# Switch head of a Perceiver block: which engine reads which of four output blocks out of PSUM, and how VectorE's steps are ordered

## The chip, the cores and the metric

The kernel runs on one core of one Trainium2 chip. The metric is the device time of one launch in microseconds (us), the median of several runs. A profile of one execution is beside it.

## The reference

The reference is three residual blocks on `x` (16 x 64 x 256 floats, 1024 tokens of width 256): a cross attention to a context of 1601 rows, a causal self attention, and the "switch head", an attention with 8 heads whose value and output projections each choose 2 of 8 experts. The change is in the switch head:

```
q, k = x Wq, x Wk                     # per head, 128 wide
xv   = einsum('bsd,hedp->bshep', x, v_w)          # 8 experts, 128 wide each
v    = einsum('bshep,bshe->bhsp', xv, gate_v)     # gated sum over the experts
att  = softmax(q k^T * SCALE);  ctx = att v
weighted = ctx[:, :, :, None, :] * gate_o[..., None]
out  = einsum('bshep,hepd->bsd', weighted, o_w)   # 8 experts, 256 wide each, gated sum
x    = x + out
```

## The kernel before, in words

The launch goes through the cross attention, the self attention and the scores of the switch head, and then, as its last stage, through the value and output projections of the switch head. This stage is one block of the function `switch_head`, from line 1448 on. It works in 64 units: 8 heads (h) by 8 token tiles (t) of 128 tokens, all written out, with i = 8h + t the number of the unit. Each engine has its own instruction list in a fixed order, and semaphores count each step.

One unit of TensorE (`head` of the last part, lines 1588 to 1616) is this:

- `values` for the next unit, first half (x = 0): 6 matmuls of 512 columns into one PSUM bank, which give four experts' values;
- `context` of this unit: one fp32 matmul of 128 columns (line 1597; two records in the trace), the attention times the gated values `vh`, into `bankC`;
- `values` for the next unit, second half: 6 matmuls more;
- `outputs` of this unit: four output blocks k = 0 to 3, each of 3 matmuls of 512 columns (line 1616), that is two experts of 256 columns. The products are of the context split in a high part `cH` and a rest `cL` with the weights split in the same way.

Three banks hold the four output blocks: block k goes to `bankU[k % 3]`, so blocks 0 and 3 share a bank. Before each block TensorE waits until the bank's last content has been read: block 0 for the read of block 3 of the unit before, blocks 1 and 2 for the read of the same block of the unit before, and block 3 for the read of block 0 of this same unit.

The four blocks are read by two engines. VectorE reads blocks 0 and 2: for each of the two experts in a block one operation multiplies by the gate and adds to `x2[:, t, :]` (function `output`, line 1526, semaphore `u_step`). ScalarE reads blocks 1 and 3: for each of the two experts one operation multiplies by the gate and writes to `part` (line 1498, semaphore `part_ready`). GpSimd then adds the pair to `acc` (function `add`, line 1457, semaphore `acc_step`).

VectorE also reduces the 8 experts' values of the next unit to `vh[:, r, :]`: a first multiplication (line 1512), then seven multiply-adds (line 1515), each waiting for the one before it, since all write the same tile (semaphore `v_step`). Its order in unit i, written out by hand in `head`, is: value 0, output (block 2 of the unit before, expert 0), value 1, output (same, expert 1), value 2, output (block 0 of this unit, expert 0), value 3, output (same, expert 1), values 4 to 7. In the last head `total` (line 1567) adds a finished tile of `acc` to `x2`, two operations in each unit from t = 2 on, and the totals of the last two tiles stand at the end, before the store of the result.

ScalarE's order in a unit: copy of `bankC` to `cH` (line 1485), copy to `cf` (line 1488), the high parts of the next head's weights (`act_cut`, line 1157: one piece in most units, two in t = 4, none in t = 0), then the reads of its two output blocks. GpSimd's order: the rest `cL` = `cf` - `cH` (line 1466), `add` of the second pair of the unit before, the rests of the next head's weights (`pool_cut`, line 1162), `add` of the first pair of this unit. TensorE's `outputs` wait for `cL`.

SyncE only loads the weights of later heads (lines 1115 and 1117), more than a head ahead.

Of the kernel before, what the change touches and what calls it, by code (L numbers as in the profile page):

```python
# [18 lines left out]
B, TQ, DM = 16, 64, 256  # L19
# [14 lines left out]
FH, FE, FP = 8, 8, 128  # L34
# [729 lines left out]
def known(i, least):  # L764

    return not isinstance(i, int) or i >= least
# [353 lines left out]
def switch_head(nc, d, s, sb, sem):  # L1120
# [314 lines left out]
    def gate_of(h, t, w, e):  # L1435
        return gate[:, bass.ds(h, 1), t, w, e:e + 1].rearrange("p a e -> p (a e)")

    with nc.Block() as block:  # L1438
# [38 lines left out]
        def _(act):  # L1477
            def head(h, par, more):
                for t in range(NT):
# [10 lines left out]
                        for kind, q in PIECES[t]:  # L1490
                            act_cut(act, h + 1, 1 - par, kind, q)
                    for x in range(2):
                        k = 2 * x + 1
                        act.wait_ge(u_full, 4 * i + k + 1)
                        if known(i, 1):
                            act.wait_ge(acc_step, 2 * (i - 1) + x + 2)
                        for e in range(2):
                            act.activation(part[:, x, e, :], bankU[k % 3][:, e * DM:e * DM + DM], ACT.Copy,  # L1498
                                           scale=gate_of(h, t, 1, 2 * k + e)).then_inc(part_ready, 1)
# [3 lines left out]
        def _(v):  # L1503
# [14 lines left out]
            def output(h, t, x, e):  # L1518

                i = NT * h + t  # L1520
                if e == 0:
                    v.wait_ge(u_full, 4 * i + 2 * x + 1)

                if known(i, NT) or x or e:
                    v.wait_ge(u_step, 4 * i + 2 * x + e if x or e else 4 * (i - NT + 1))
                v.scalar_tensor_tensor(out=x2[:, t, :], in0=bankU[2 * x % 3][:, e * DM:e * DM + DM],  # L1526
                                       scalar=gate_of(h, t, 1, 4 * x + e), in1=x2[:, t, :],
                                       op0=ALU.mult, op1=ALU.add).then_inc(u_step, 1)

            def head(h, par, more):  # L1530


                for t in range(NT):
                    i = NT * h + t
                    nh, npar, nt = follower(h, par, t)
                    go = t + 1 < NT or more
                    before = known(i, 1)
                    bh, bt = (h, t - 1) if t else (h - 1, NT - 1)
                    if go:
                        value(nh, nt, 0)  # L1540
                    if before:
                        output(bh, bt, 1, 0)
                    if go:
                        value(nh, nt, 1)
                    if before:
                        output(bh, bt, 1, 1)
                    if go:
                        value(nh, nt, 2)
                    output(h, t, 0, 0)
                    if go:  # L1550
                        value(nh, nt, 3)
                    output(h, t, 0, 1)
                    if go:
                        for e in range(4, FE):
                            value(nh, nt, e)
                    if not more and t >= 2:
                        total(t - 2)

# [19 lines left out]
        def _(pe):  # L1578
# [21 lines left out]
            def outputs(h, par, t):  # L1600
# [4 lines left out]
                for k in range(4):  # L1605

                    if k == 0 and known(i, 1):
                        pe.wait_ge(part_ready, 4 * i)
                    elif k == 1 and known(i, 1):
                        pe.wait_ge(part_ready, 4 * i - 2)  # L1610
                    elif k == 2 and known(i, 1):
                        pe.wait_ge(u_step, 4 * i)
                    elif k == 3:
                        pe.wait_ge(u_step, 4 * i + 2)
                    for q, (a, b) in enumerate(((cH, oH), (cH, oL), (cL, oH))):
                        mm = pe.matmul(bankU[k % 3], a[:, t % 2, :], b[par][:, 512 * k:512 * k + 512],  # L1616
                                       start=(q == 0), stop=(q == 2))
# [112 lines left out]
```

## Time and profile before

| what | value |
|---|---|
| median of 3 runs | 1430.47 us (1429.4 to 1431.6) |
| the profiled execution: its time | 1431.22 us |
| its span in the trace | 1429.4 us |
| the stage of the 64 units (first output matmul to last) | 1046.38 to 1421.23 us |
| TensorE busy over the span | 1329.5 us (93%) |
| VectorE, ScalarE, GpSimd busy over the span | 934.2, 848.6, 634.6 us |

How to read it: times count from the span's start. PE is TensorE's matmuls, PEld its weight loads, which run beside the matmuls, DVE VectorE, ACT ScalarE, POOL GpSimd. A weight load (LDWEIGHTS) goes ahead of its matmul, and it is the load that waits on a semaphore. The idle time in brackets is that of the engine just before the instruction, with what ended it. Matmuls overlap their neighbours in the records, so that the distance of two starts tells the pace, not the length of one. `late_ps` is the whole PSUM, `x` in the names is the tile `x2`, `f_vh` is `vh`, `f_c` is `cf`.

### The profile page before, as it was taken

The numbers are of one execution on the slowest core, as the hardware profiler recorded it, in microseconds if no ns is written. First come the engines' busy times: TensorE is split into PE (matmuls) and PEld (weight loads), VectorE is DVE, ScalarE is ACT, GpSimd is POOL, SyncE is SP. The second block draws the span as 40 slices with busy tenths as digits, with TensorE's granted clock in tenths as the row PEclk, the third lists the DMA queues.
The fourth block names the chain that finished last, engine by engine and source line by source line (L and its number), as shares of the span: only waits on it lengthen the run. The fifth ranks groups of instructions, "written<-read, shape, count | busy, mean of one in ns | idle before, by whom it ended". The sixth has DMA issues, their size and how long they took to land. (4 is left out here: it accounts for less than half of the span.)

```text
span 1429.4 us, 35940 instructions
## 1 busy us (share of the span) xinstructions
PE 1329.5 (93%) x14426; PEld 1129.9 (79%) x14426; DVE 934.2 (65%) x2482; ACT 848.6 (59%) x1562; POOL 634.6 (44%) x502
## 2 busy tenths in 40 slices
PE   6889999999999999999999957758899999999997
PEld 5578988898889888888988846647677777777775
DVE  7466677667666776676677335417966676667776
ACT  4357767767677677677776736655634444444432
POOL 2624333434343434433342024322257776777764
PEclk9989999999999999999999968779999999999998
DMA  4413223323323332333231260000011101110000
GB/s 127 120 49 86 73 74 80 86 71 76 80 76 79 77 81 74 78 80 81 72 79 48 51 227 2 1 1 1 1 60 59 56 5 60 60 59 1 1 1 30
DMA packets 70293, 86.47 MB, mean 60 GB/s; under 512 B 18304, under 2 KB 56944, under 8 KB 68848
## 3 DMA queue, kind: packets, MB, share of 16 engines
q1 hardware_dynamic: 70128, 84.18, 21.1%
q8 instruction: 115, 1.88, 0.6%
q14 instruction: 50, 0.41, 0.1%
HBM read 54.78 MB, written 3.15 MB: 41 GB/s over the span
## 5 line engine op out<-in xcount | busy, mean ns | idle before, releaser
L458 ACT ACTIVATE pT<-ps,mcols 128x512 f32<-128x512 f32 (+1 forms) x416 | 309.1, 775 | 94.1 <-PE ps L391 56.6
L514 POOL TENSOR_TENSOR cL<-ctx,cH 128x512 fp32r<-128x512 f32 (+1 forms) x64 | 123.0, 1921 | 440.3 <-ACT cH L417 358.4
L470 DVE TENSOR_TENSOR kHL<-ps,kHL 64x512 fp32r<-64x512 f32 (+2 forms) x256 | 146.5, 572 | 191.1 <-ACT kHL L430 186.6
L477 DVE CUSTOM_DVE_ANT_0 ps<-ps,mneg 128x512 f32<-128x512 f32 (+1 forms) x384 | 232.0, 650 | 33.7 <-PE ps L354 31.4
L390 PE MATMUL ps<-qh,kHL 128*128 128x256 f32 (+1 forms) x832 | 218.9, 286 | 0.1
L391 PE MATMUL ps<-q,k 128*128 128x256 f32 (+1 forms) x832 | 214.5, 281 | 0.0
L1498 ACT ACTIVATE f_part<-late_ps,f_gate 128x256 f32<-128x256 f32 x256 | 107.3, 471 | 164.4 <-PE late_ps L1616 164.4
L354 PE MATMUL ps<-kHL,qh 128*128 128x512 f32 (+2 forms) x512 | 174.7, 374 | 8.7 <-issue 5.2
L1457 POOL TENSOR_TENSOR f_acc<-f_acc,f_part 128x512 f32<-128x512 f32 x128 | 165.2, 1291 | 33.5 <-ACT f_part L1498 33.5
L1515 DVE SCALAR_TENSOR_TENSOR f_vh<-late_ps,f_gate,f_vh 128x128 f32<-128x128 f32 x448 | 155.2, 346 | 7.6 <-PE late_ps L1588 0.2
L390 PEld LDWEIGHTS ps<-qh,kHL 128*128 128x128 f32 (+1 forms) x832 | 153.7, 185 | 8.1 <-ACT pT L458 1.5
L430 ACT ACTIVATE kHL<-ps 64x512 fp32r<-64x512 f32 (+2 forms) x256 | 127.5, 498 | 53.5 <-PE ps L341 49.2
L391 PEld LDWEIGHTS ps<-q,k 128*128 128x128 f32 (+1 forms) x832 | 153.3, 184 | 7.1
L1526 DVE SCALAR_TENSOR_TENSOR x<-late_ps,f_gate,x 128x256 f32<-128x256 f32 x256 | 122.3, 478 | 43.7 <-PE late_ps L1616 43.6
L348 PE MATMUL ps<-wH,cH 128*128 128x256 f32 (+1 forms) x416 | 119.0, 286 | 0.0
L348 PE MATMUL ps<-wH,cL 128*128 128x256 f32 (+1 forms) x416 | 118.3, 284 | 0.0
L348 PE MATMUL ps<-wL,cH 128*128 128x256 f32 (+1 forms) x416 | 118.2, 284 | 0.0
L354 PEld LDWEIGHTS ps<-kHL,qh 128*128 128x128 f32 x512 | 92.2, 190 | 30.4 <-DVE mx L477 11.1
L405 PE MATMUL ps<-pT,V 128*17 128x64 f32 x6656 | 114.7, 220 | 0.1
L405 PEld LDWEIGHTS ps<-pT,V 128*17 128x17 f32 x6656 | 95.2, 97 | 21.4 <-issue 15.1
L1588 PE MATMUL late_ps<-f_vH,f_xH 128*128 128x512 f32 x256 | 107.0, 418 | 3.1 <-PEq L1201 3.1
L1616 PE MATMUL late_ps<-f_oH,f_cH 128*128 128x512 f32 x256 | 108.0, 422 | 1.1 <-POOL f_cL L1466 1.1
(201 smaller groups left out, 2927.6 us busy)
## 6 DMA issues: line engine op xcount, KB each, us to landing
k<-kHL SPq DMA_DIRECT2D x192, 128.0 KB, 2.4
ctx<-in_ctxT SPq DMA_DIRECT2D x32, 512.0 KB, 4.6
vraw<-in_vw SPq DMA_DIRECT2D x8, 1024.0 KB, 5.0
oraw<-in_ow SPq DMA_DIRECT2D x8, 1024.0 KB, 7.1
ctx<-in_ctxT SPq DMA_DIRECT2D x16, 321.0 KB, 3.8
ctx<-in_ctxT SPq DMA_DIRECT2D x16, 256.0 KB, 4.1
m<-in_mask SPq DMA_DIRECT2D x16, 200.1 KB, 4.0
q_store<-pT SPq DMA_DIRECT2D x2, 1024.0 KB, 4.9
```

The costliest lines, as they stand in the source:

```text
L348: mm = pe.matmul(bank(n)[0:kw, z * DM:z * DM + DM], a[:, r, k, a0:a0 + kw], b[:, 1, k, :], start=(q == 0), stop=(q == len(prods) - 1))
L354: mm = pe.matmul(bank(n)[:, 0:w], qh[:, j % QR, i // 2, (i % 2) * P:(i % 2) * P + P], kHL[par][:, i // 2, k0:k0 + w], start=True, stop=True)
L390: pe.matmul(o, kHL[b % 2][:, h, a:a + kw], qh[:, b % QR, h, :], start=True, stop=False, skip_group_check=True)
L391: mm = pe.matmul(o, k2[:, at, h, col:col + kw], q2[:, b % 2, h, :], start=False, stop=True, skip_group_check=True)
L405: mm = pe.matmul(psO[r:r + DK + 1, x * TQ:x * TQ + TQ], V[b % 2][0:kw, t, h, :], pT[0:kw, g % PTR, h * TQ:h * TQ + TQ], start=(t == 0 and ...
L430: act.activation(kHL[par][rows, 2 * i + g, k0:k0 + w], bank(n)[rows, 0:w], ACT.Copy).then_inc(k_hi, 1)
L458: act.activation(pT[0:kw, g % PTR, c], psS[0:kw, u % 3, :], ACT.Exp, bias=s["mcols"][0:kw, 1, t, b:b + 1], scale=s["mcols"][0:kw, 0, t, b: ...
L470: v.tensor_tensor(kHL[par][other, 2 * i + g, k0:k0 + w], bank(n)[rows, 0:w], kHL[par][rows, 2 * i + g, k0:k0 + w].bitcast(F32), ALU.subtra ...
L477: v.tensor_tensor_reduce(bank(n)[:, 0:w], bank(n)[:, 0:w], bias, 1.0, -3e38, ALU.add, ALU.max, mx[:, par, i, c:c + 1]).then_inc(maxed, 1)
L514: pool.tensor_tensor(cL[:, x % 2, :, 0:w], ctx[:, x % 2, :, 0:w], cH[:, x % 2, :, 0:w].bitcast(F32), ALU.subtract)\
L1457: pool.tensor_tensor(acc[:, t, :, :], acc[:, t, :, :], part[:, x, :, :], ALU.add).then_inc(acc_step, 1)
L1515: v.scalar_tensor_tensor(out=vh[:, r, :], in0=src, scalar=gate_of(h, t, 0, e), in1=vh[:, r, :], op0=ALU.mult, op1=ALU.add).then_inc(v_step, 1)
```

## The change

ScalarE reads blocks 0 and 2, VectorE blocks 1 and 3. TensorE's waits are turned over accordingly: block 0 now waits for VectorE's read of block 3 of the unit before, block 1 for VectorE's read of block 1 of the unit before, block 2 for ScalarE's, and block 3 for ScalarE's read of block 0. In VectorE's list the steps no longer alternate: both outputs of block 3 of the unit before, then values 0 to 7, then both outputs of block 1. No instruction is added or removed.

```
@@ scalar
                     for x in range(2):
-                        k = 2 * x + 1
+                        k = 2 * x
                         act.wait_ge(u_full, 4 * i + k + 1)
@@ vector
             def output(h, t, x, e):
                 i = NT * h + t
+                k = 2 * x + 1
                 if e == 0:
-                    v.wait_ge(u_full, 4 * i + 2 * x + 1)
+                    v.wait_ge(u_full, 4 * i + k + 1)
...
-                v.scalar_tensor_tensor(out=x2[:, t, :], in0=bankU[2 * x % 3][:, e * DM:e * DM + DM],
-                                       scalar=gate_of(h, t, 1, 4 * x + e), in1=x2[:, t, :],
+                v.scalar_tensor_tensor(out=x2[:, t, :], in0=bankU[k % 3][:, e * DM:e * DM + DM],
+                                       scalar=gate_of(h, t, 1, 2 * k + e), in1=x2[:, t, :],
@@ vector, head
+                    if before:
+                        for e in range(2):
+                            output(bh, bt, 1, e)
                     if go:
-                        value(nh, nt, 0)
-                    if before:
-                        output(bh, bt, 1, 0)
-                    if go:
-                        value(nh, nt, 1)
-                    if before:
-                        output(bh, bt, 1, 1)
-                    if go:
-                        value(nh, nt, 2)
-                    output(h, t, 0, 0)
-                    if go:
-                        value(nh, nt, 3)
-                    output(h, t, 0, 1)
-                    if go:
-                        for e in range(4, FE):
+                        for e in range(FE):
                             value(nh, nt, e)
+                    for e in range(2):
+                        output(h, t, 0, e)
                     if not more and t >= 2:
                         total(t - 2)
@@ tensor, outputs
                     if k == 0 and known(i, 1):
+                        pe.wait_ge(u_step, 4 * i)
+                    elif k == 1 and known(i, 1):
+                        pe.wait_ge(u_step, 4 * i - 2)
+                    elif k == 2 and known(i, 1):
                         pe.wait_ge(part_ready, 4 * i)
-                    elif k == 1 and known(i, 1):
-                        pe.wait_ge(part_ready, 4 * i - 2)
-                    elif k == 2 and known(i, 1):
-                        pe.wait_ge(u_step, 4 * i)
                     elif k == 3:
-                        pe.wait_ge(u_step, 4 * i + 2)
+                        pe.wait_ge(part_ready, 4 * i + 2)
```

## Rows read from the trace of the kernel before

**Rows 1.** The stage by windows: span, then PE, PEld, DVE, ACT, POOL busy, granted clock, DMA

```profile
1046.00:1422.00 376.00, 373.71 (x1641) 292.64 (x1639) 266.05 (x771) 164.41 (x438) 260.47 (x247) 1.00 0.08 29
```

**Rows 2.** Waits from 900 us on: who waited for whom, us in total, times, longest

```profile
POOL f_cL L1466 <- ACT f_c L1488: 86.0, 64, 3.8
...
PEld late_ps L1616 <- DVE x L1526: 17.6, 63, 0.3
```

**Rows 3.** Timeline of one unit: start us, us long, engine, line, operation, tiles

```profile
1184.76 0.40 PE L1588 MATMUL late_ps<-f_vH,f_xH 128*128 128x512 f32 x1
...
1186.35 0.35 DVE L1512 TENSOR_SCALAR f_vh<-late_ps,f_gate 128x128 f32<-128x128 f32 x1 [1.03 <-PE late_ps L1588]
...
1186.61 0.48 DVE L1526 SCALAR_TENSOR_TENSOR x<-late_ps,f_gate,x 128x256 f32<-128x256 f32 x1
...
1187.00 0.34 DVE L1515 SCALAR_TENSOR_TENSOR f_vh<-late_ps,f_gate,f_vh 128x128 f32<-128x128 f32 x1
...
1187.09 0.46 POOL L1466 TENSOR_TENSOR f_cL<-f_c,f_cH 128x128 fp32r<-128x128 f32 x1 [1.43 <-ACT f_c L1488]
...
1187.60 0.19 PEld L1616 LDWEIGHTS late_ps<-f_oH,f_cH 128*128 128x128 f32 x1
...
1187.76 0.40 PE L1616 MATMUL late_ps<-f_oH,f_cH 128*128 128x512 f32 x1
...
1188.67 0.48 DVE L1526 SCALAR_TENSOR_TENSOR x<-late_ps,f_gate,x 128x256 f32<-128x256 f32 x1 [0.67 <-PE late_ps L1616]
...
1189.36 0.84 ACT L1498 ACTIVATE f_part<-late_ps,f_gate 128x256 f32<-128x256 f32 x2 [2.34 <-PE late_ps L1616]
...
1189.62 0.40 PE L1616 MATMUL late_ps<-f_oH,f_cL 128*128 128x512 f32 x1
1189.72 1.50 DVE L1515 SCALAR_TENSOR_TENSOR f_vh<-late_ps,f_gate,f_vh 128x128 f32<-128x128 f32 x4
1189.85 0.19 PEld L1616 LDWEIGHTS late_ps<-f_oH,f_cH 128*128 128x128 f32 x1 [0.27 <-DVE x L1526]
...
1190.19 0.40 PE L1616 MATMUL late_ps<-f_oL,f_cH 128*128 128x512 f32 x1
...
1190.66 0.40 PE L1588 MATMUL late_ps<-f_vH,f_xH 128*128 128x512 f32 x1
...
1190.86 0.84 ACT L1498 ACTIVATE f_part<-late_ps,f_gate 128x256 f32<-128x256 f32 x2 [0.67 <-PE late_ps L1616]
```

**Rows 4.** Timeline: ScalarE in, and GpSimd behind, a unit with two weight pieces

```profile
1212.95 0.84 ACT L1498 ACTIVATE f_part<-late_ps,f_gate 128x256 f32<-128x256 f32 x2 [1.29 <-PE late_ps L1616]
...
1216.59 0.46 POOL L1466 TENSOR_TENSOR f_cL<-f_c,f_cH 128x128 fp32r<-128x128 f32 x1 [0.44 <-ACT f_c L1488]
```

**Rows 5.** Timeline of the last two units and the end

```profile
1413.40 0.39 PE L1616 MATMUL late_ps<-f_oH,f_cL 128*128 128x512 f32 x1
...
1413.99 0.39 PE L1616 MATMUL late_ps<-f_oL,f_cH 128*128 128x512 f32 x1
...
1415.07 0.49 PE L1597 MATMUL late_ps<-f_pT,f_vh 128*128 128x128 f32 x2 [0.45 <-DVE f_vh L1515]
...
1416.62 0.50 PE L1616 MATMUL late_ps<-f_oH,f_cH 128*128 128x512 f32 x1 [1.07 <-POOL f_cL L1466]
...
1420.23 1.00 DVE L1526 SCALAR_TENSOR_TENSOR x<-late_ps,f_gate,x 128x256 f32<-128x256 f32 x2 [0.67 <-PE late_ps L1616]
...
1421.15 0.97 DVE L1567 TENSOR_TENSOR x<-x,f_acc 128x256 f32<-128x256 f32 x2
1421.27 0.84 ACT L1498 ACTIVATE f_part<-late_ps,f_gate 128x256 f32<-128x256 f32 x2 [1.48 <-PE late_ps L1616]
...
1423.47 0.98 DVE L1567 TENSOR_TENSOR x<-x,f_acc 128x256 f32<-128x256 f32 x2 [1.35 <-POOL f_acc L1457]
```

**Rows 6.** VectorE's lines 1526 and 1567: count, duration in ns minimum/median/maximum

```profile
L1526 DVE SCALAR_TENSOR_TENSOR x<-late_ps,f_gate,x x256: 472/477/486, 1047.3 to 1420.8; 128x256 f32<-128x256 f32 x128
...
L1567 DVE TENSOR_TENSOR x<-x,f_acc x16: 415/426/704, 1391.5 to 1424.0; 128x256 f32<-128x256 f32 x16
```

## The prediction, made before the changed kernel was run

> **What bounds the kernel now.** I read the windows first: in the stage of the 64 units the matmul engine is busy for 373.71 of 376 us at a granted clock of 1.00, VectorE for 266, GpSimd for 260, ScalarE for 164 [rows 1]. So only TensorE's pace sets this stage, and the other three matter through what they make it wait for. The waits came second: one wait of TensorE recurs, the weight load of an output block held by VectorE's line 1526, 63 times, 17.6 us together [rows 2]. Third the timeline, to see which block that is and what the wait costs the matmuls.
>
> A unit lasts 1190.66 - 1184.76 = 5.90 us [rows 3]. From the first matmul of block 0 to the last of block 2, eight steps take 1189.62 - 1187.76 = 1.86 us, that is 0.2325 us a step. The two steps after that, over the border from block 2 to block 3, take 1190.19 - 1189.62 = 0.57 us instead of 0.465: 0.105 us are lost. The load of block 3 stood idle for 0.27 us, a normal gap between loads being 0.2325 - 0.19 = 0.04, so it was 0.23 late, and a prefetched load hides 0.12 of that. The same place in unit 62 loses 1413.99 - 1413.40 - 0.465 = 0.125 us [rows 5]. The cause can be read in the same rows: block 3 goes to block 0's bank, and VectorE starts reading block 0 at 1188.67 but puts value 3 between the two reads, so that the bank is released at about 1189.81 and the load starts at 1189.85 [rows 3].
>
> **Part 1: block 0 goes to ScalarE.** Block 0 is full for its reader at offset 3.91 us in the unit (1188.67 - 1184.76; offsets are from the first values matmul, always). ScalarE is idle then: it stood idle for 2.34 us before its first pair in this unit, and that pair began only at offset 4.60 [rows 3]; in a unit with two weight pieces it was still idle for 1.29 us [rows 4], and 0.69 of these are what the read moves forward. Both engines start 0.44 us after the third matmul of their block, so no other latency is due. Its pair lasts 0.84 us, so the bank is free at 3.91 + 0.84 = 4.75, and with 0.04 to 0.07 until TensorE sees it the load may start at 4.82. Unhindered it would start with the third matmul of block 2 at 4.86. The wait is over in time, by 0.04 us; even if it were 0.1 late, the load of block 0 at 1187.60, which starts 0.07 behind the step before, still has its matmul on the grid at 1187.76. So 0.105 to 0.125 us go in each unit. I take the middle, 0.115 us, for units 0 to 61: 62 x 0.115 = 7.1 us. Bounds: 62 x 0.105 = 6.5 and 62 x 0.125 = 7.75 us. (Unit 62 is counted in the tail; unit 63 has no such wait.)
>
> **Part 2: the other banks.** Block 3 is full at offset 6.10, or 1190.86 - 1190.66 = 0.20 in the next unit [rows 3]; VectorE needs 0.92 us of its time for a pair (1421.15 - 1420.23 [rows 5]) and the pair ends 1.00 after its start, at 1.20. Block 0 of the next unit needs its bank at 2.84 (1187.60 - 1184.76): 1.6 us of slack. Block 1's bank is released in the unit before, block 2's by ScalarE at about 5.30 + 0.84 = 6.14, that is 0.3 in the next unit. GpSimd gets its first pair at 4.75 instead of 5.44 and its second a whole block earlier; it does the same work. Behind a unit with two weight pieces it was idle for 0.44 us before `cL` [rows 4]; a unit shorter by 0.115 leaves 0.3. Nothing of this is on the path: cost 0, cover lost only if GpSimd were 0.3 us late.
>
> **Part 3: VectorE's values together.** This costs VectorE time. Alternating, a value step is followed by an independent output after 1186.61 - 1186.35 = 0.26 us and this by the next value after 0.39; four chained values take 1.50 us, so (1.50 - 0.34) / 3 = 0.387 a step [rows 3]. A pair of chained outputs takes 0.92. Per unit before: 4 x 0.65 + 3 x 0.387 + 0.26 = 4.02 us. After: 7 x 0.387 + 0.26 + 2 x 0.92 = 4.81 us. It is 0.79 us more, and the new unit lasts 5.785. Placed in the unit: the pair of block 3 from 0.17 to 1.1; values 0 to 3 from 1.59 (their bank is full then) to 3.1; values 4 to 7 from about 3.2 to 4.63, since their bank is full 0.04 after the six matmuls of the second half end, at 1187.53 + 0.40 (one step of 0.23 before block 0); the pair of block 1 is full at 4.60, from 4.63 to 5.55. VectorE waits again at the end, 0.4 us. The context needs the values at about 7.1, so there are over 2 us of slack. Cost 0 in heads 0 to 6.
>
> Chained steps 0.387 apart and unchained ones 0.26 apart are what the rows show. The Trainium skill (VectorE: DVE Perf Modes, "The DRAIN you can't avoid") says that the next operation does not start until the pipe is empty and that a semaphore on each costs nothing extra; by that rule grouping would cost VectorE nothing, and here the trace disagrees: the grouping costs 0.13 us for each alternation lost. By the rule VectorE would not be late in the last head (part 4), and the tail would give up to 0.5 us more; for heads 0 to 6 both give the same.
>
> **Part 4: last head and tail.** From t = 2 on VectorE also has the totals, 0.9 us a pair, but one operation took up to 0.704 instead of 0.426 us [rows 6]. The Trainium skill (SBUF — State Buffer, "SBUF: two separate sides") has VectorE operations with two SBUF inputs blocked while GpSimd runs; the total is of this kind, the outputs with one input in PSUM are not, and these stay within 472 to 486 ns, so the trace agrees. With one such delay a unit costs VectorE 4.81 + 0.9 + 0.28 = 5.99 us against 5.785, but the waiting time is in this sum too: the totals now start at 5.6 to 5.8 and end at about 6.8, the pair of block 3 then ends at 7.8, i.e. 2.0 of the next unit, where block 0 needs it at 2.84. So no loss until the last unit. There the values are done early, and the context can follow block 3 at about 1414.35 instead of 1415.07 [rows 5]. With the 1.55 us from it to block 0 as before, block 0 could start at 1415.9; but its bank is released at 7.84 of unit 62, which begins at 1413.40 - 4.86 = 1408.54: at 1416.38 instead of 1416.62, a gain of 0.24 (0.7 if VectorE is not late). At the very end the last total waited for GpSimd until 1423.47, or 6.85 after block 0's start. Now VectorE takes block 3 when it is full, 1421.27 - 1416.62 = 4.65 after, and needs 0.92 + 0.92 until the last total: 6.49, a gain of 0.36. Tail together 0.6 us, between 0.2 and 1.1.
>
> **Sum.** 7.1 + 0.6 = 7.7 us off the profiled execution's own time: 1431.22 - 7.7 = 1423.5. This execution is 0.75 above the median of the runs, so the median falls from 1430.47 to 1422.8 us. With the bounds (6.7 to 8.9) 1421.6 to 1423.8.
>
> **Rivals.**
> A. Another wait takes over at block 0. The load there starts 0.07 us behind its step even now, released by GpSimd's `cL` (ends at 1187.09 + 0.46 = 1187.55 [rows 3]), and the profile's chain of waits runs through GpSimd. Against it: this path starts at the same unit's context and moves with it; GpSimd was idle for 1.43 us before it. Only if the release by ScalarE or `cL` slips by some 0.1 to 0.15 us is half of the gain lost: 3.6 us, 1426.9.
> B. The change doesn't do what it says: block 3 is still held, by ScalarE's pair starting late or by the bank being released later than the pair's end. This needs 4.82 to become 5.1, the value today. Nothing in the rows holds ScalarE; time 1430.0, from the tail alone.
> C. VectorE becomes the bound, slower than before. Place: every unit, through block 0's new wait on the read of block 3 and through the context's wait for the values. The deciding point is a chain of 5.90 us a unit. The rows give 4.81, so the twelve operations would have to be 0.09 us longer each; at 0.1 each (6.01 us) the stage costs 64 x 0.11 = 7 us more, 1437.5. For it speaks that eight values and two pairs stand in a row nowhere in these rows; against it that each step's spacing is taken from rows of the same operations.
>
> **Chances.** Forecast 0.77, A 0.10, B 0.07, C 0.06. Below 0.2% (2.9 us) this kernel's measurement cannot tell a change from none: faster needs under 1427.6. A lies at that bound, and I give it 0.07 to faster and 0.03 to no change; B is no change, C slower: 0.84, 0.10, 0.06. The range goes from 1420.8 (the low bound and the 0.8 us that the runs differ) to 1427.3, which takes in most of A and leaves out B and C.
>
> **What would show it.** Right: no wait of the load at line 1616 for ScalarE's line 1498 or VectorE's line 1526, all steps in the outputs 0.23 apart, units of 5.78 to 5.79 us; VectorE's busy time unchanged, its idle time per unit less; ScalarE starting its pairs at 3.9 and 5.3. Part 3 is wrong if values 0 to 7 take more than 3.1 us in a row with both banks full; part 4 if the last context still waits for line 1515, or block 0 in the last head waits for line 1526 ahead of unit 63. The forecast as a whole is wrong if the unit stays at 5.85 us or more.

## The result, and the profile after

The changed kernel took 1419.63 us in the median of 6 runs (1417.52 to 1420.9), the kernel before on the same chips 1429.12 us (1426.59 to 1431.6). The ratio is 0.9933, 95% interval 0.9918 to 0.9948: faster by 0.7%, as forecast in direction, but by more. The forecast was 1422.8 us, and the time lies 1.2 us below the range's lower end of 1420.8. The profiled execution took 1420.67 us (span 1418.8) where 1423.5 was forecast. The forecast was subtracted from 1430.47 us, the median of three runs of the kernel before; the six runs here put that kernel at 1429.12. So the medians differ by 9.5 us, where the profiled executions differ by 1431.22 - 1420.67 = 10.55. Timed again beside the last experiments, the changed kernel came to 0.9921 (0.9903 to 0.9938).

The gain of the profiled executions lies in the stage of the 64 units. From the start of the first output matmul to the start of the last it lasted 1420.84 - 1046.38 = 374.46 us before and 1410.50 - 1046.65 = 363.85 us after. The waits of TensorE in this stage are gone but for the last unit (waits from 900 us on, the changed kernel; the outputs are now line 1608, the values 1580, the context 1589):

```profile
ACT f_part L1498 <- PE late_ps L1608: 112.1, 128, 2.5
...
DVE x L1527 <- PE late_ps L1608: 21.5, 60, 2.3
...
PEld late_ps L1608 <- POOL f_cL L1466: 2.1, 1, 2.1
...
PE late_ps L1608 <- DVE x L1527: 2.0, 1, 2.0
```

The row of 63 waits and 17.6 us of [rows 2] has no successor. One unit of the changed kernel in the timeline, to be read beside [rows 3]:

```profile
1180.96 0.39 PE L1580 MATMUL late_ps<-f_vH,f_xH 128*128 128x512 f32 x1
1181.16 1.00 DVE L1527 SCALAR_TENSOR_TENSOR x<-late_ps,f_gate,x 128x256 f32<-128x256 f32 x2 [0.33 <-PE late_ps L1608]
...
1182.09 0.39 PE L1580 MATMUL late_ps<-f_vH,f_xL 128*128 128x512 f32 x1
...
1182.52 0.35 DVE L1512 TENSOR_SCALAR f_vh<-late_ps,f_gate 128x128 f32<-128x128 f32 x1 [0.35 <-PE late_ps L1580]
...
1182.90 2.74 DVE L1515 SCALAR_TENSOR_TENSOR f_vh<-late_ps,f_gate,f_vh 128x128 f32<-128x128 f32 x7
...
1183.26 0.46 POOL L1466 TENSOR_TENSOR f_cL<-f_c,f_cH 128x128 fp32r<-128x128 f32 x1 [1.52 <-ACT f_c L1488]
...
1183.93 0.40 PE L1608 MATMUL late_ps<-f_oH,f_cH 128*128 128x512 f32 x1
...
1184.83 0.84 ACT L1498 ACTIVATE f_part<-late_ps,f_gate 128x256 f32<-128x256 f32 x2 [1.64 <-PE late_ps L1608]
...
1185.56 0.99 DVE L1527 SCALAR_TENSOR_TENSOR x<-late_ps,f_gate,x 128x256 f32<-128x256 f32 x2
...
1185.78 0.39 PE L1608 MATMUL late_ps<-f_oH,f_cL 128*128 128x512 f32 x1
1185.79 0.19 PEld L1608 LDWEIGHTS late_ps<-f_oH,f_cH 128*128 128x128 f32 x1
1186.01 0.39 PE L1608 MATMUL late_ps<-f_oH,f_cH 128*128 128x512 f32 x1
...
1186.69 0.39 PE L1580 MATMUL late_ps<-f_vH,f_xH 128*128 128x512 f32 x1
```

The order is the predicted one: ScalarE's pair of block 0 at offset 3.87 (predicted 3.9), VectorE's pair of block 3 at 0.20 (0.17), values from 1.56 (1.59), the pair of block 1 at 4.60 (4.63). Block 3's load starts at once with the third matmul of block 2. What is to be seen beyond that: the unit lasts 1186.69 - 1180.96 = 5.73 us, not 5.785, and the five steps from 1180.96 to 1182.09 take 1.13 us, 0.226 us each. Before, the same steps took 0.229 to 0.234 (the averages below).

To see where this comes from, the distance of each matmul's start to the next was averaged over 61 units of the trace. In ns, the unit from the first values matmul on; groups: six of the first half of the values, the context with its two records and the step behind it, the rest of the second half, eight steps of blocks 0 to 2, and the four steps from the third matmul of block 2 to the end:

```
before   234 230 229 232 231 230 | 108 30 315 | 232 233 233 229 235 | 233 232 231 229 230 230 229 229 | 242 337 235 233
changed  227 227 227 227 227 228 | 108 29 314 | 235 233 236 224 235 | 234 231 228 228 231 229 229 228 | 227 227 227 227
```

The unit fell from 5.890 to 5.721 us, by 169 ns: 125 in the two steps at the border to block 3 (242 + 337 - 2 x 227), 14 in the two steps behind them, 23 in the six values steps after that, and the other 7 in the rest and in rounding. The prediction had 115, of which all was placed in the first item. A second execution of the changed kernel gave 5.716 us, so a difference of 5 ns between the units of two kernels means nothing here.

### The profile page after: what moved, and what is told of

It reads as the page before. It is cut to its first block and busy times, and to the rows that moved or that the text cites. A ratio compares the mean times of both kernels' runs of the same rounds, so it can differ in the third digit from the quotient of the medians.

```text
span 1418.8 us, 35940 instructions
## 1 busy us (share of the span) xinstructions
PE 1318.5 (93%) x14426; PEld 1134.4 (80%) x14426; DVE 966.5 (68%) x2482; ACT 848.6 (60%) x1562; POOL 633.2 (45%) x502
## 5 line engine op out<-in xcount | busy, mean ns | idle before, releaser
L354 PEld LDWEIGHTS ps<-kHL,qh 128*128 128x128 f32 x512 | 92.2, 189 | 30.5 <-DVE mx L477 11.2
L1608 PE MATMUL late_ps<-f_oH,f_cH 128*128 128x512 f32 x256 | 100.9, 394 | 2.0 <-DVE x L1527 2.0
```

The source lines that it names most:

```text
L354: mm = pe.matmul(bank(n)[:, 0:w], qh[:, j % QR, i // 2, (i % 2) * P:(i % 2) * P + P], kHL[par][:, i // 2, k0:k0 + w], start=True, stop=True)
```

## The experiments

Stage lengths are compared first of all, because the part ahead of the stage, the same code in all kernels, ended between 1040.7 and 1046.7 us in the profiled executions (the start of the first output matmul). These 6 us are more than most of the kernels differ by. Unit is the mean of 61 units of one profiled execution. The stage is given twice, to the start of block 0 of the last unit and to the start of the last output matmul, because TensorE's granted clock fell in the last unit of some executions from 1.00 to 0.50 (from 2.4 to 1.2 GHz). These are that unit's eleven steps in ns:

```
before           338 235 235 427 427 426 427 427 426 427 417
changed          307 229 233 265 427 426 427 427 426 427 427
changed, again   306 233 231 226 227 370 427 426 427 427 426
totals early     310 227 226 227 227 226 227 227 226 227 227
```

TensorE had waited 1.07 us ahead of this unit's block 0 in the kernel before ([rows 5]) and 1.97 us in the changed one. In "totals early" and five more of the kernels below (both late releases, alternating with block 3, short value steps, context twice) the clock stayed at 1.00 there, though one of them waited as long (context twice, 1.86 us). The unit took 4.21, 4.02, 3.73 and 2.58 us in the four rows, so up to 1.6 us in the comparison of two stages up to the last matmul is the clock and not the kernel. Up to the last unit's block 0 the change gains 370.24 - 359.83 = 10.41 us.

| kernel | unit, us | stage to the last block 0, us | stage to the last matmul, us | ratio to before (95%) |
|---|---|---|---|---|
| before | 5.890 | 370.24 | 374.46 | 1 |
| changed | 5.721 | 359.83 | 363.85 | 0.9933 (0.9918 to 0.9948) |
| changed, again | 5.716 | 359.52 | 363.25 | 0.9921 (0.9903 to 0.9938) |
| swap only | 5.974 | 377.04 | 381.17 | 1.0065 (1.005 to 1.008) |
| grouping only | 6.495 | 408.12 | 412.33 | 1.0292 (1.0275 to 1.031) |
| before, block 0's reads adjacent | 5.767 | 362.94 | 366.74 | 0.9955 (0.9938 to 0.9971) |
| changed, release late by 256 columns | 5.858 | 368.58 | 371.28 | 0.9997 (0.9983 to 1.001) |
| changed, release late by 128 columns | 5.749 | 362.07 | 364.69 | 0.9948 (0.9931 to 0.9966) |
| changed, alternating with block 3 | 5.934 | 372.90 | 375.52 | one run, 1430.61 us |
| changed, short value steps | 5.712 | 359.17 | 361.75 | one run, 1420.01 us |
| changed, context of the unit before | 5.713 | 359.71 | 363.62 | one run, 1418.97 us |
| changed, context twice | 5.967 | 374.99 | 377.60 | one run, 1435.74 us |
| changed, context first, totals early | 5.713 in heads 0 to 6 | 363.47 | 367.38 | 0.9957 (0.9943 to 0.997) |
| changed, totals early | 5.721 | 359.64 | 362.22 | 0.9919 (0.9901 to 0.9937) |

**The two parts alone.** First the swap of the engines with VectorE's old order (the order is given in a comment):

```
                     for x in range(2):
-                        k = 2 * x + 1
+                        k = 2 * x
...
                     # VectorE: value 0, block 3 e0, value 1, block 3 e1, value 2,
                     # block 1 e0, value 3, block 1 e1, values 4 to 7
```

> Only the first part of the change: ScalarE reads blocks 0 and 2, VectorE 1 and 3, and VectorE's list alternates values and outputs as in the kernel before. Theory S (a weight load held back costs the delay of its matmul, and after it a slower pace of the matmuls, 231 to 233 ns a step instead of 227, until the next six or more have passed): block 3 is no longer held, but the values now end later, since value 3 stands behind the wait for block 1: block 1 is full at 4.6 us in the unit, then 2 x 0.65 + 3 x 0.387 + 0.34 bring the last value to 7.2, and the context wants it at 5.72 + 1.36 = 7.08. So the stall moves to the context, about 0.1 us late, mostly hidden: unit 5.75 to 5.90 us, total 1421 to 1430 us. Theory V (the matmul pace is slower wherever VectorE alternates values and outputs, so that the excess gain came from the grouping): unit 5.85 to 5.90, total 1427 to 1431 us.

Measured: slower than before, 5.974 us a unit, ratio 1.0065; the expected range ended at 5.90. The weight loads and VectorE in the timeline:

```profile
1180.51 0.30 PEld L1598 LDWEIGHTS late_ps<-f_pT,f_vh 128*128 128x128 f32 x2 [0.33 <-DVE f_vh L1515]
...
1182.15 0.19 PEld L1617 LDWEIGHTS late_ps<-f_oH,f_cH 128*128 128x128 f32 x1 [0.20 <-POOL f_cL L1466]
...
1183.85 0.48 DVE L1527 SCALAR_TENSOR_TENSOR x<-late_ps,f_gate,x 128x256 f32<-128x256 f32 x1 [1.56 <-PE late_ps L1617]
...
1184.25 0.34 DVE L1515 SCALAR_TENSOR_TENSOR f_vh<-late_ps,f_gate,f_vh 128x128 f32<-128x128 f32 x1
...
1184.90 1.50 DVE L1515 SCALAR_TENSOR_TENSOR f_vh<-late_ps,f_gate,f_vh 128x128 f32<-128x128 f32 x4
...
1186.45 0.30 PEld L1598 LDWEIGHTS late_ps<-f_pT,f_vh 128*128 128x128 f32 x2 [0.34 <-DVE f_vh L1515]
```

VectorE sits idle for 1.56 us in front of block 1 with value 3 behind it, its values end at 1186.40, and the load of the next context, at 1186.45, was held for them. The stall is moved, as expected, but a second one follows it: the load of the first output block is held too. The row names `cL`, but over 62 units this load started 0.117 us after the end of VectorE's second read of block 3 (0.116 at the least), as it does in the alternating run below, where `cL` is long done; where `cL` releases it, as in the kernel before and the changed one, it starts 0.05 us after `cL`. The five values steps ahead of the held context ran at 227 ns in a kernel that alternates, which speaks against theory V. Second, the grouping with the old engines (its order in comments again):

```
-                    # value 0, block 2 e0, value 1, block 2 e1, value 2, block 0 e0, value 3, block 0 e1, values 4 to 7
+                    # block 2 e0 and e1, values 0 to 7, block 0 e0 and e1
```

> Only the second part: the kernel before with its reading engines (VectorE 0 and 2), but VectorE's values together, both outputs of block 2 ahead and both of block 0 behind them. Both theories: block 0 is full at 3.9, but VectorE is in its values until 4.63, so the shared bank is released at 5.63, block 3's load starts 0.8 us late instead of 0.23 and its matmul about 0.7 late: unit about 6.45 us, total 1429 + 64 x 0.56 = 1465 us. Grouping alone is a loss.

Measured: 6.495 us against the expected 6.45, ratio 1.0292. Block 3's load stood held for 0.87 us and its matmul with it:

```profile
1181.35 0.19 PEld L1607 LDWEIGHTS late_ps<-f_oH,f_cH 128*128 128x128 f32 x1 [0.87 <-DVE x L1526]
1181.35 0.50 PE L1607 MATMUL late_ps<-f_oH,f_cH 128*128 128x512 f32 x1 [0.43 <-DVE x L1526]
```

So either part alone is a loss, of 0.65% and 2.9%, and both together are a gain of 0.7%.

**Which part of the grouping is needed.** In the changed kernel the values 0 and 1 were put among the reads of block 3 again:

```
                     if before:
-                        for e in range(2):
-                            output(bh, bt, 1, e)
-                    if go:
-                        for e in range(FE):
-                            value(nh, nt, e)
+                        # value 0, block 3 e0, value 1, block 3 e1, values 2 to 7
                     for e in range(2):
                         output(h, t, 0, e)
```

> The changed kernel's engines, but VectorE alternates values 0 and 1 with the two outputs of block 3, as the kernel before did, and only the read of block 1 stands behind the values. If what made the swap alone slow was the place of the wait for block 1 (ahead of value 3) and not the alternation, this is as fast as the changed kernel: unit 5.72 us, stage 364 us, with 0.26 us less of VectorE's time per unit. If the alternation itself costs, 5.78 us or more.

Measured: 5.934 us. The expectation missed, and the timeline of this kernel says why:

```profile
1184.20 0.35 DVE L1512 TENSOR_SCALAR f_vh<-late_ps,f_gate 128x128 f32<-128x128 f32 x1 [1.38 <-PE late_ps L1585]
1184.47 0.48 DVE L1527 SCALAR_TENSOR_TENSOR x<-late_ps,f_gate,x 128x256 f32<-128x256 f32 x1
...
1184.95 0.46 POOL L1466 TENSOR_TENSOR f_cL<-f_c,f_cH 128x128 fp32r<-128x128 f32 x1 [1.74 <-ACT f_c L1488]
1185.12 0.48 DVE L1527 SCALAR_TENSOR_TENSOR x<-late_ps,f_gate,x 128x256 f32<-128x256 f32 x1
...
1185.71 0.19 PEld L1613 LDWEIGHTS late_ps<-f_oH,f_cH 128*128 128x128 f32 x1 [0.36 <-POOL f_cL L1466]
1185.74 0.48 PE L1613 MATMUL late_ps<-f_oH,f_cH 128*128 128x512 f32 x1
```

The row names `cL` as the releaser, but `cL` ended at 1185.41, 0.3 us before the load. What ended at 1185.60, 0.11 before it, is VectorE's second read of block 3, which holds the bank that block 0 now waits for; over 62 units the load started 0.117 us after that read's end, 0.116 at the least. Block 3 is full early, but its read stands behind value 0, whose bank is full only at 1.56 in the unit. So the position of block 3's reads, ahead of the values, is what the new wait of block 0 needs. The prediction gave this wait 1.6 us of slack; with one value in front nothing is left of it, and the unit loses 213 ns.

**The least change that gives most of the gain.** In the kernel before, one line was moved:

```
                     output(h, t, 0, 0)
-                    if go:
-                        value(nh, nt, 3)
                     output(h, t, 0, 1)
+                    if go:
+                        value(nh, nt, 3)
```

> The kernel before with one step moved: value 3 goes behind the two outputs of block 0, which now stand together; all else alternates as before and VectorE keeps blocks 0 and 2. The bank is released at 3.91 + 1.00 = 4.91, block 3's load starts at about 4.95, 0.1 us late, which a prefetched load hides. Theory S: no matmul is delayed and the pace after it is 227 ns: unit 5.72 to 5.75 us, total 1419.5 to 1421.5 us, the whole gain of the change with one line. Theory V: only the delay goes and the pace stays at 231 to 233: unit 5.78, total 1422.5 us.

Measured: 5.767 us, 0.9955, between the two expectations. Of the 169 ns a unit 123 are gained. Block 3's load is still held a little, 7.4 us in 46 units (in all 62 it starts some 0.12 us behind the start of the matmul ahead of it, in the changed kernel within 0.01), and its matmul hardly moves (steps 228 and 235 ns instead of 242 and 337), but the six values steps behind it are at 228 to 234. In 7 units the context waited for the values.

```profile
PEld late_ps L1616 <- DVE x L1526: 7.4, 46, 0.2
PEld late_ps L1597 <- DVE f_vh L1515: 3.2, 7, 1.3
```

**A held load in the changed kernel.** ScalarE's release of block 0 was made late by one more read ahead of its pair:

```
+                        if x == 0:
+                            act.activation(junk[:, 0:256], bankU[k % 3][:, 0:256], ACT.Copy)
                         for e in range(2):
                             act.activation(part[:, x, e, :], ...)
```

> The changed kernel with one more ScalarE read of 256 columns of block 0 into an unused tile ahead of its pair, so that the bank shared by blocks 0 and 3 is released 0.42 us later: ScalarE starts at 3.87, 0.42 + 0.84 bring the release to 5.13 and the load to 5.18, 0.35 late of 4.83, of which 0.11 is hidden. VectorE's order is the changed one. Theory S: 0.24 us of delay and about 0.05 us of slower pace behind it, the six values steps after it at 229 to 233 ns: unit 6.01 us, total 1419.6 + 63 x 0.29 = 1438 us. Theory V: 0.24 us alone, the values steps at 227 ns: unit 5.96 us, 1434.7 us.

Measured: 5.858 us, ratio 0.9997: nearly all of the gain is gone, 137 of 169 ns a unit and all of it by the runs' times, with VectorE's order untouched. Both expected units, 6.01 and 5.96, were too long. The extra read put ScalarE's pair only 0.28 us back, not 0.42, and the load was held for 0.25 us, nearly as before:

```profile
1182.35 0.38 ACT L1499 ACTIVATE f_junk<-late_ps 128x256 f32<-128x256 f32 x1 [1.64 <-PE late_ps L1611]
...
1182.63 0.83 ACT L1501 ACTIVATE f_part<-late_ps,f_gate 128x256 f32<-128x256 f32 x2
...
1183.51 0.19 PEld L1611 LDWEIGHTS late_ps<-f_oH,f_cH 128*128 128x128 f32 x1 [0.25 <-ACT f_part L1501]
1183.53 0.48 PE L1611 MATMUL late_ps<-f_oH,f_cH 128*128 128x512 f32 x1
```

Its steps, in the same form as above:

```
changed  227 227 227 227 227 228 | 108 29 314 | 235 233 236 224 235 | 234 231 228 228 231 229 229 228 | 227 227 227 227
late     232 231 229 230 230 229 | 108 30 314 | 233 234 234 227 235 | 233 230 230 227 230 230 228 229 | 231 328 234 234
```

Of the 137 ns that a unit lost, 105 are at the held matmul (231 + 328 - 454), 14 in the next two steps and 18 in the six values steps. The slow steps of the first half, which had seemed to belong to the kernel before, come back with the held load. They are not an effect of the extra ScalarE read as such: the run with adjacent reads has them too, and it has no such read. The smaller dose:

> The changed kernel with an extra ScalarE read of 128 columns of block 0 ahead of its pair: the shared bank is released about 0.17 us later, the load of block 3 starts 0.05 to 0.1 us late. With the run before (256 columns, load 0.25 late, 137 ns a unit lost) it gives the cost against the lateness. If lateness below 0.1 is hidden fully: unit 5.72 us and ratio 0.993. If a load that is held at all puts the matmuls behind it on the slow pace: unit 5.74 to 5.77 us, as where VectorE's two reads were put side by side (5.767), ratio 0.995.

Measured: 5.749 us, ratio 0.9948 (same edit with 128 columns). The view lists 22 loads as held, 3.5 us together, but in 61 of 62 units the load started 0.11 us behind the start of the matmul ahead of it. The held matmul's steps are 229 and 233 ns, and the six values steps are at 228 to 232. So a load that is a little late costs 8 ns at its own matmul (229 + 233 - 454) and 28 ns in the unit.

**Where the slow steps come from.** VectorE's values 1 to 7 were cut to 16 columns:

```
-                src = psV[:, 2 * r + e // 4, (e % 4) * FP:(e % 4) * FP + FP]
+                n = FP if e == 0 else 16
+                src = psV[:, 2 * r + e // 4, (e % 4) * FP:(e % 4) * FP + n]
```

> The changed kernel, but VectorE's value steps 1 to 7 work on 16 of the 128 columns (part of the computation is left out), so that VectorE is much less busy while the second half of the values and block 0 run. Same number of instructions, waits and semaphores. Theory V2 (the slow steps of 233 to 236 ns behind the context come from VectorE reading PSUM beside them): these steps fall to 227, unit 5.66 us. Theory S: they stay, unit 5.71 to 5.72 us.

Measured: 5.712 us, and behind the context the steps 235 233 236 224 235 as in the changed kernel. The length of VectorE's reads beside them is not the cause. Next, the outputs without the wait for this unit's context (two waits of ScalarE and GpSimd were set one unit later to match):

```
-                pe.wait_ge(c_lo, i + 1)
+                pe.wait_ge(c_lo, max(i, 1))
...
-                        mm = pe.matmul(bankU[k % 3], a[:, t % 2, :], ...
+                        mm = pe.matmul(bankU[k % 3], a[:, (t - 1) % 2 if i else 0, :], ...
```

> The changed kernel, but the output blocks of a unit multiply the context of the unit before (the result is another one), so that the load of block 0 does not wait for this unit's cH, cf and cL. Theory S1: the load is not held, and the slow pace behind the context ends within the second half of the values: unit 5.67 to 5.70 us. Theory S2: the steps of the second half stay at 233 to 236, only the 0.08 us of the held load go and the outputs run at 227 throughout: unit 5.70 to 5.72.

Measured: 5.713 us, steps behind the context 235 233 236 224 231 236 228 232 231 and then 227: ten steps from the context on, then the even pace. That is theory S2. The hold of block 0's load by `cL` had cost the changed kernel 8 ns a unit against its first execution (5.721) and 3 against its second (5.716), no more. With the context ahead of both halves of the values:

```
-                    if go:
-                        values(nh, npar, nt, 0)
                     context(h, t)
                     if go:
+                        values(nh, npar, nt, 0)
                         values(nh, npar, nt, 1)
...
+                    if not more and t >= 2:     # VectorE: behind the read of block 3
+                        total(t - 2)
```

> The changed kernel with two moves. TensorE runs the context of a unit ahead of both halves of the next unit's values instead of between them, so that six more matmuls lie between the context and the first output block, whose load now starts 0.08 us behind its step, held by GpSimd's cL; and in the last head the totals go behind the read of block 3 and ahead of the values. Theory S1 (the slow pace after the context, 233 to 236 ns, is kept up by the held load of block 0): that load is no longer held, the pace falls back to 227 before the outputs, unit 5.72 - 0.03 to 0.05 = 5.67 to 5.69 us, 2 to 3 us less than the changed kernel; tail 0.6 us shorter since block 0 of the last unit no longer waits for VectorE behind a total; ratio to before 0.990 to 0.992. Theory S2 (the slow pace belongs to the context itself and lasts a set number of matmuls): 12 or more steps pass anyway, unit 5.70 to 5.72, only the tail is gained.

Measured: 5.713 us in heads 0 to 6, and the same nine steps in the same order behind the context, wherever it stands, then 227 to the end of the unit. In the last head (units 56 to 61) the unit grew from 5.71 to 6.29 us: the context now wants the values 1.4 us earlier, and the totals in front of them made them late.

```profile
PEld late_ps L1589 <- DVE f_vh L1515: 5.3, 5, 1.2
...
PE late_ps L1589 <- DVE f_vh L1515: 3.2, 5, 0.7
```

At last a second context matmul per unit, ahead of the first half:

```
                     if go:
+                        if known(NT * h + t, 1):
+                            # the waits of context(h, t), then the same matmul without its semaphore
                         values(nh, npar, nt, 0)
                     context(h, t)
```

> The changed kernel with each unit's context matmul issued once more ahead of the first half of the next unit's values, into the same bank, read by nobody; no wait is held by it. Theory S2 (each break in the stream of 512-column matmuls, a held load or a context, is followed by about ten slower steps, 235 233 236 224 231 236 228 232 231 ns instead of 227): the matmul itself costs 0.224 us (its 108 + 29 + 314 ns less one step), and the six steps behind it turn from 227 to 235 233 236 224 231 236, or 33 ns more: unit 5.721 + 0.224 + 0.03 = 5.975 us. Null theory: its own time alone, 5.945 us, the steps stay at 227.

Measured: 5.967 us, against 5.975 by theory S2 and 5.945 by the null theory. Averaged over 62 units, the added matmul is followed by 108 29 314 and then 235 233 236 224 232 ns, and the last seven steps of the unit are at 227 to 228. The timeline shows it in steps of 10 ns:

```profile
1150.64 0.38 PE L1620 MATMUL late_ps<-f_pT,f_vh 128*128 128x128 f32 x2
1150.77 0.48 PE L1580 MATMUL late_ps<-f_vH,f_xH 128*128 128x512 f32 x1
1151.09 0.40 PE L1580 MATMUL late_ps<-f_vL,f_xH 128*128 128x512 f32 x1
1151.32 0.40 PE L1580 MATMUL late_ps<-f_vH,f_xL 128*128 128x512 f32 x1
1151.56 0.40 PE L1580 MATMUL late_ps<-f_vH,f_xH 128*128 128x512 f32 x1
```

**The tail.** Only VectorE's totals were moved:

```
                     if before:
                         for e in range(2):
                             output(bh, bt, 1, e)
+                    if not more and t >= 2:
+                        total(t - 2)
...
                     for e in range(2):
                         output(h, t, 0, e)
-                    if not more and t >= 2:
-                        total(t - 2)
```

> The changed kernel with one move in the last head: VectorE's totals go behind the read of block 3 and ahead of the values, instead of behind the read of block 1. In the changed kernel block 0 of the last unit began 2.2 us after the context, held by VectorE's read of block 3, which stood behind a total. With the move that read comes first: block 0 begins 1.55 us after the context, the tail is 0.5 to 0.7 us shorter. The values end 0.9 to 1.2 us later in this head, at up to 5.9 of a unit; the context, between the two halves of the values, wants them at 7.08, so nothing is held there. If the values are late all the same (as with the context moved ahead), the last head's units grow by 0.1 us or more and nothing is left. Stage 363.2 us against 363.85; ratio to before within 0.001 of the changed kernel's.

Measured: no gain. The ratio is 0.9919 against 0.9921 for the changed kernel beside it. The stage up to the last matmul is 1.0 us shorter (362.22 against 363.25), but that is the clock: the last unit took 2.58 us at a granted clock of 1.00 here and 3.73 us there, most of it at 0.50. Up to the last unit's block 0 the stage is 359.64 against 359.52 us. Block 0 of the last unit does begin earlier, 1.96 us after the context instead of 2.38 (1.55 was expected), but in the last head the units grew to 5.776 us (units 56 to 61) and 5.96 us (unit 62), from another cause than expected: the total now runs when GpSimd wants `cL`, which took 0.73 us instead of 0.46.

```profile
1397.26 0.98 DVE L1559 TENSOR_TENSOR x<-x,f_acc 128x256 f32<-128x256 f32 x2
...
1397.83 0.73 POOL L1466 TENSOR_TENSOR f_cL<-f_c,f_cH 128x128 fp32r<-128x128 f32 x1 [1.95 <-ACT f_c L1488]
```

The second of the two totals in the first row started at 1397.82, 0.01 us before `cL`, and kept its 0.43 us. This is the total of [rows 6] from the other side: there VectorE's operation was the longer one, and GpSimd's had started first (a total of 0.70 us at 1409.06, inside a GpSimd `add` from 1408.19 to 1409.48). The Trainium skill (SBUF — State Buffer, "SBUF: two separate sides") says that whichever of the two starts first keeps the shared pair for its instruction. Both agree.

> The changed kernel as it is, on the same chip as the three others, for comparison: unit 5.72 us, stage 363.9 us, ratio to before 0.9933.

Measured: unit 5.716, stage 363.25 us, ratio 0.9921, its interval overlapping that of the first timing.

## Why the prediction was right or wrong

**What bounds the kernel, and which wait goes: right.** Block 3's load was held by VectorE's reads of block 0, and with ScalarE's read it is not. A load held again for 0.25 us by one more ScalarE read brought the time back to that of before.

**Part 1, the size of the term: wrong, and this is the step that failed.** The term was 0.115 us a unit, measured were 0.169, over 62 units 10.5 us instead of 7.1. (It is not all of the miss: the forecast lay 3.2 us above the measured median, and 1.35 us of these are that the kernel before measured 1429.12 and not the 1430.47 us that the sum started from. From 1429.12 a gain of 7.7 us would have given 1421.4, inside the range.) What was wrong in the term is the base pace. The prediction took 0.2325 us from the eight steps of blocks 0 to 2 and counted as lost only what the two steps at the border had above it. But that one unit was read in steps of 10 ns, where 61 units average 0.230, and these eight steps are themselves slowed by the context ahead of them; the undisturbed pace is 0.227. So the two border steps had lost 125 ns, not 115, the two steps after them 14, and the six values steps 23: 162 of the 169 ns. That the steps after a stall can be slow was in the rows ([rows 3] has 1190.66 - 1190.19 = 0.47 us for two steps, 16 ns above 0.454) and was taken for the normal pace.

**That 0.12 us of lateness is hidden by the prefetch: only half right.** The matmul of a load that is about 0.1 us late is delayed by 8 or 9 ns only, but the steps behind it are slower; two runs lost 28 and 46 ns a unit in this way (the second also has some held contexts in it). In the changed kernel no load of block 3 was late.

**Part 2, the other banks: right in the changed order.** Block 0 was not held by block 3's read, except in the last unit. The prediction didn't say that this depends on block 3's reads standing ahead of value 0; the alternating experiment showed 213 ns a unit for one value in front.

**Part 3, VectorE's time: right in the sum.** The values took 0.38 + 2.74 = 3.12 us from first start to last end, predicted 3.05, the pairs of outputs 1.0. The prediction had set more than 3.1 us, with both banks full, as the sign that part 3 is wrong. The 0.07 us above 3.05 are a wait for the second bank: six of the seven starts follow at 0.386 to 0.387 us, and only value 4 starts 0.46 us after value 3. VectorE's busy time went up from 934.2 to 966.5 us, which the prediction's list of signs had as unchanged: the records of alternating operations overlap, those of chained ones don't. The windows show it:

```profile
1050.00:1370.00 320.00, 320.00 (x1415) 251.35 (x1414) 222.80 (x652) 144.31 (x383) 231.23 (x219) 1.00 0.09 34
```

```profile
1050.00:1370.00 320.00, 320.00 (x1457) 262.76 (x1456) 260.24 (x673) 147.87 (x392) 236.36 (x224) 1.00 0.09 34
```

The first is the kernel before, the second the changed one, the same 320 us: 42 more matmuls in it, and 37 us more of VectorE. The spacings of part 3 hold after the change too: chained values follow each other at 0.387 us, and the first read of block 1, which waits for none of them, starts 0.27 us after the last value (1182.90 + 2.74 - 0.35 = 1185.29 to 1185.56), before that has ended. The prediction took from the Trainium skill (VectorE: DVE Perf Modes, "The DRAIN you can't avoid") only that the next operation waits for the pipe. The same section adds that an operation which is not held starts earlier, and the 0.27 us agree with that; that a semaphore costs nothing extra does not hold here, 0.387 against 0.27 us.

**Part 4, the tail: its first item did not come, the second did, in part by luck.** The last unit's block 0 waited for VectorE's read of block 3, which stood behind a total, and not for `cL`:

```profile
1404.12 0.38 PE L1589 MATMUL late_ps<-f_pT,f_vh 128*128 128x128 f32 x2
...
1404.44 0.98 DVE L1559 TENSOR_TENSOR x<-x,f_acc 128x256 f32<-128x256 f32 x2
...
1405.33 1.00 DVE L1527 SCALAR_TENSOR_TENSOR x<-late_ps,f_gate,x 128x256 f32<-128x256 f32 x2
...
1406.48 0.47 PE L1608 MATMUL late_ps<-f_oH,f_cH 128*128 128x512 f32 x1 [1.97 <-DVE x L1527]
```

But this read ended at 2.2 us of the following unit, not at 2.0, and the load followed it by 0.11 us. So from the start of unit 62 to block 0 of the last unit it was 8.04 us before and 1406.48 - 1398.39 = 8.09 after: the first item, 0.24, is missing. From block 0 of the last unit to the end of the last total it was 1424.45 - 1416.62 = 7.83 us before and 1413.89 - 1406.48 = 7.41 after, so the second item, 0.36, came out at 0.42. Of these 0.42, 0.19 are in the last unit's matmuls themselves (4.21 against 4.02 us), where the lower clock took eight steps before and seven after; the prediction had no such term.

**The rivals.** A, another wait at block 0, did not come: the hold by `cL` costs 3 to 8 ns. B is refuted by the waits. C, VectorE as the bound, did not come in the changed order. The mechanism that it named first, block 0's new wait, is what made the alternating variant slow. No rival stood for a gain larger than that of the stall itself; the 0.8 us of the range below the bounds stood for the spread of the runs.

What stays open is why the steps are slow behind a break. It is not the length of VectorE's reads beside them. It comes behind a context matmul and behind a held load, though not with the same steps. Behind a context it ends after about ten steps; behind a held load these kernels don't show the end, as the next context follows after eight. Which part of TensorE or of its instruction supply makes it, these runs don't tell.

## What to carry to other kernels

When an engine's stream has a stall in every period, the steps around the stall are no base for the pace without it: look for the longest undisturbed run of the same instruction in the trace (the start of a stage, another stage, the steps farthest behind the last break), and price a stall as its delay plus what the steps behind it lose. When readers of a shared buffer are swapped, each new wait makes the place of its read in the reader's list part of the change: list what stands ahead of that read and when it can start. When stages are compared by one trace each, look at the granted clock at their ends first: here a stage looked 1.0 us shorter for the clock alone. A change of two parts that belong together should not be judged by either part alone; here both alone were slower.

## What the runs showed of the hardware that was not expected

- At a granted clock of 1.00, weight load and matmul of 512 columns followed each other 0.227 us apart when undisturbed; behind a context matmul with no stall ahead of it the steps were 235 233 236 224 231 236 228 232 231 and then 227, 43 ns in all (context of the unit before, context first). The first four are the same in every kernel whose six steps ahead of the context ran at 227, but for the one where the context itself was held (swap only). Behind a load held for 0.25 us the eight steps after it lost 32 ns (14 and 18), beside the delay itself.
- A weight load late by about 0.1 us delays its own matmul by under 10 ns, while the unit loses 28 ns.
- One more ScalarE read of 256 columns (0.38 us by its record) put the next one back by 0.28 us only.
- In the last unit TensorE's granted clock fell from 1.00 to 0.50 in some executions and not in others, which made its eleven steps 3.7 to 4.2 us long instead of 2.6.
- The start of the last stage varied between 1040.7 and 1046.7 us over the profiled executions of kernels whose code up to there is the same. It goes with the time that TensorE had spent at a granted clock of 0.50 ahead of it: 85.3 and 88.7 us in the two executions that start earliest (1040.7 and 1040.8), 92.2 to 99.0 us in six (1042.6 to 1045.8), 105.8 us in the other six (1045.5 to 1046.7).
